# Transformer block on one core: the projection of the batch three ahead moves to the third and fourth head steps, its normalisation to the first

## The chip, the core and the metric

The kernel runs on one core of one Trainium2 chip. The metric is the device time of one execution in microseconds (us); the time before is the median of three runs. A core has five engines that run side by side and wait for each other by semaphores: TensorE (PE in the profile, its weight loads PEld), VectorE (DVE), ScalarE (ACT), GpSimd (POOL) and SyncE (SP), which here only issues DMAs.

## What is computed

The reference is one transformer block over 16 batches of 256 tokens of width 128, with 16 attention heads of width 8. In short:

```python
mod = (silu(c) @ wmod).reshape(16, 6, 1, 128)      # shifts, scales and gates per batch
h = layernorm(x) * (1 + ca) + sa
q, k, v = h @ w_q.T, h @ w_k.T, h @ w_v.T          # 16 heads of 8
q, k = rope(q), rope(k)
att = softmax(q @ k.T / sqrt(8))
x = x + ga * (att @ v @ w_o.T)
h = layernorm(x) * (1 + cb) + sb
h = relu(s0 * (concat(h, -h) @ K0)) * 2            # K0, K1, K2 hold +1 and -1; 512 wide
h = relu(s1 * (h @ K1)) * 2
x = x + gb * (s2 * (h @ K2))
```

## The kernel before

A prologue prepares batches 0 to 2. Then come 16 iterations, one for each batch b, and behind them the feed-forward part in eight groups of two batches. This case is about the iterations. One iteration has 16 head steps, h = 0 to 15, and all engines walk through the same numbering, each in its own program order. Iteration 0 is written out, 1 to 8 are a loop of two turns with four iterations each, 9 to 15 are written out again.

In head step h PE does these things in this order:

- `shifted_scores` (L1048): the scores of head h of batch b with the row maximum subtracted inside the product. They go to one of two PSUM banks `S2`; ACT turns them into exponentials (`exps`, L512). The scores of head h may be written only when the exponential of head h-2 is done.
- `scores_for_max` (L1025): the scores of head (h + 7) mod 16 of the next batch (from h = 9 on: of the one after it), whose maximum DVE takes (`maximum`, L710). There are three banks `S1`. Heads 13 and 15 share one, so the scores of head 15 (step 8) wait for the maximum of head 13 (step 6), and head 1 of the next batch (step 10) waits for the maximum of head 15 (step 8).
- In some steps, pieces of other stages. `weigh_values` (L1060) multiplies exponentials and values: for batch b-1 in steps 0 and 1, for b in steps 4, 6, 8, 9, 13 and 15. `turn_y` (L1072) in steps 3 and 7, `turn_y_back` (L1078) in step 10 and `project_out` (L1087) in step 15 finish batch b-1. `turn_max` (L1036) in step 11 turns the maxima of batch b+1 for ACT's `copy_mt` (MROW, L530).
- The preparation of batch b+3: `turn_x` (L988) transposes the normalised tokens in step 7, `project_qk` (L1003) projects q and k in step 8, and `project_v` (L1013) projects v in step 11.

ACT's share of the preparation is `normalise` (XH, L480, two instructions) in step 4 and `modulate` (HT, L496) in step 7. DVE's is `turn_qk` (TURNED, L702) in step 8. Behind `turn_qk` come four DMAs that SP issues (`swap`, L280), then five additions and subtractions of GpSimd (`rotate_and_split`), and six more DMAs of SP (`whole_stack`, L269) that write the stack `ST` of batch b+3. PE reads that stack for the first time in step 9 of iteration b+1.

SP works strictly in the order of its program, which in iteration b is: clear the maximum rows of b+3 (L285), the four swap DMAs of b+3, the DMA of the maximum rows of b+1 (`max_rows`, L274, which waits for ACT's MROW), and the six stack DMAs of b+3. PE needs the maximum rows in step 0 of iteration b+1.

DVE also has `normalise_y` (RDEN and YN, L734 and L736) in steps 4 and 7, which PE waits for in step 7 (`turn_y` writes the same bank again) and in step 10; `split_max` (NPART) in step 8; `add_attention` in step 15; and the statistics of batch b+4 at the start of an iteration.

Three tables set which head step each of these stands in; in each engine's own program a piece stands behind that step's scores, exponential or maximum.

Of the kernel before, what the change touches and what calls it, by code (L numbers as in the profile page):

```python
# [23 lines left out]
LEAD = 7  # L24


PE_AT = dict(values=(4, 6, 8, 9, 13, 15), turn_x=7, qk=8, v=11, turn_max=11, turn_y0=3, turn_y1=7, turn_y_back=10, out=15)
ACT_AT = dict(normalise=4, modulate=7, copy_v=13, copy_ot0=9, copy_ot1=1, copy_mt=11, copy_yt=10)
FIRST_AT = dict(turn=2, blocks=(6, 7, 10, 11))
DVE_AT = dict(y0=4, y1=7, turn=8, split=8, add=15)  # L30


class Batch:
# [36 lines left out]
def adaln_block(nc: bass.Bass, x, wq, wk, wv, wo, rope, eye, c_t, wmod, k0, k1, k2, scales, gate_rows, out):  # L70
# [6 lines left out]
    with ctx:  # L77
# [393 lines left out]
        def _(act):  # L471
# [3 lines left out]
            def normalise(b):  # L475

                wait(act, ln_ready, b.count(1, 1))
                wait(act, xT_ready, b.count(1, 0))
                for t in range(TILES):
                    ins = act.activation(XH[:, t, :], X[:, at(b), t, :], ACT.Identity,  # L480
                                         bias=LN[:, 3, t:t + 1], scale=LN[:, 1, t:t + 1])
                ins.then_inc(xhat_ready, 1)
# [8 lines left out]
            def modulate(b):  # L491

                wait(act, xT_ready, b.count(1, 1))
                if b.known == 0:
                    act.wait_ge(mod_step, 2)
                act.activation(HT[:, :], PA[:, 0:SEQ], ACT.Identity, bias=col(MOD, 0, b),  # L496
                               scale=col(MOD, 1, b)).then_inc(hT_ready, 1)

            def copy_v(b):
                wait(act, v_ready, b.count(1, 1))  # L500
                wait(act, pv_ready, b.count(4, -4 * (RING - 1)))
                if b.known is not None and b.known < RING:
                    act.wait_ge(ones_set, b.known + 1)
                act.activation(VS[b.slot][:, :, :, 0:HEAD_DIM],
                               projection_bank(b, "v")[:, 0:SEQ].rearrange("p (t h d) -> p t h d", t=TILES, h=HEADS),
                               ACT.Copy).then_inc(v_copied, 1)
# [7 lines left out]
            def copy_ot(b, half):  # L514
                wait(act, pv_ready, b.count(4, 2 * half + 2))
                wait(act, y_turned, b.count(2, 0))
                act.activation(OTS[:, 2 * half:2 * half + 2, :], OT[:, :, :],  # L517
                               ACT.Copy).then_inc(ot_copied, 1)

            def copy_yt(b):  # L520
                wait(act, yT_ready, b.count(1, 1))
                wait(act, o_ready, b.count(1, 0))
                act.activation(YT[:, :], PB[:, 0:SEQ], ACT.Copy).then_inc(yT_copied, 1)
# [8 lines left out]
            def iteration(b):  # L532
                tail, prep = b.plus(-1), b.plus(3)
                for h in range(HEADS):
                    if b.exists():
                        exps(b, h)
                    if tail.exists():
                        if h == ACT_AT["copy_ot1"]:
                            copy_ot(tail, 1)
                        if h == ACT_AT["copy_yt"]:  # L540
                            copy_yt(tail)
                    if prep.exists():
                        if h == ACT_AT["normalise"]:
                            normalise(prep)
                        if h == ACT_AT["modulate"]:
                            modulate(prep)
                        if h == ACT_AT["copy_v"]:
                            copy_v(prep)
                    if b.exists() and h == ACT_AT["copy_ot0"]:
                        copy_ot(b, 0)  # L550
# [81 lines left out]
        def _(dve):  # L632
# [64 lines left out]
            def turn_qk(b):  # L697
                wait(dve, k_ready, b.count(1, 1))
                wait(dve, sum_ready, b.count(1, 0))
                wait(dve, part1, b.count(1, 0))  # L700
                qk = PA[:, :].rearrange("p (a t) -> p a t", a=2).unsqueeze(2).to_broadcast([LANES, 2, 2, SEQ])
                dve.tensor_tensor(TURNED[:, :, :].rearrange("p a (r t) -> p a r t", r=2), qk,  # L702
                                  ROPE[:, :, :].rearrange("p a (r t) -> p a r t", r=2), ALU.mult).then_inc(turned_k, 1)
# [9 lines left out]
            def split_max(b):  # L713
                wait(dve, max_ready, b.count(HEADS, HEADS))
                wait(dve, mT_ready, b.count(1, 0))
                if b.known == 0:
                    dve.wait_ge(npart_set, 1)
                nm = NMAX[:, b.pair]
                part = NPART[:, :, :].rearrange("p t (a c n) -> p t a c n", a=2, c=SLOTS)
                dve.tensor_copy(part[:, :, :, 0, :], nm).then_inc(mpart_step, 1)  # L720
                wait(dve, mpart_step, b.count(3, 1))
                dve.tensor_tensor(NREST[:, :, :, :], nm, part[:, :, :, 0, :], ALU.subtract).then_inc(mpart_step, 1)
                wait(dve, mpart_step, b.count(3, 2))
                dve.tensor_copy(part[:, :, :, 1, :], NREST[:, :, :, :]).then_inc(mpart_step, 1)
                wait(dve, mpart_step, b.count(3, 3))
                dve.tensor_tensor(part[:, :, :, 2, :], NREST[:, :, :, :], part[:, :, :, 1, :],
                                  ALU.subtract).then_inc(mparts_ready, 1)

            def normalise_y(b, t):
                wait(dve, y_turned, b.count(2, t + 1))  # L730
                if t == 0:
                    wait(dve, yT_ready, b.count(1, 0))
                y = PB[:, :].rearrange("p (h c) -> p h c", c=32)
                dve.reciprocal(RDEN[:, t, :], y[:, :, HEAD_DIM]).then_inc(rden_ready, 1)  # L734
                wait(dve, rden_ready, b.count(2, t + 1))
                dve.tensor_tensor(YN[:, t, :].rearrange("p (h d) -> p h d", d=HEAD_DIM), y[:, :, 0:HEAD_DIM],  # L736
                                  RDEN[:, t, :].unsqueeze(2).to_broadcast([LANES, HEADS, HEAD_DIM]),
                                  ALU.mult).then_inc(y_normed, 1)

            def add_attention(b):  # L740
                wait(dve, o_ready, b.count(1, 1))
                xs = X[:, at(b), :, :] if b.known is not None else X[:, at(b), :, :].rearrange("p o t e -> p (o t) e")
                dve.tensor_tensor(xs, PA[:, 0:SEQ].rearrange("p (t e) -> p t e", t=TILES), xs,
                                  ALU.add).then_inc(x1_ready, 1)

            def iteration(b):
# [4 lines left out]
                for h in range(HEADS):  # L751
# [7 lines left out]
                    if tail.exists():  # L759
                        if h == DVE_AT["y0"]:  # L760
                            normalise_y(tail, 0)
                        if h == DVE_AT["y1"]:
                            normalise_y(tail, 1)
                        if h == DVE_AT["add"]:
                            add_attention(tail)
                    if prep.exists():
                        if h == DVE_AT["turn"]:
                            turn_qk(prep)
                    if b.plus(1).exists() and h == DVE_AT["split"]:
                        split_max(b.plus(1))  # L770
# [197 lines left out]
        def _(pe):  # L968
# [96 lines left out]
            def turn_y(b, t):  # L1065
                if t == 0:
                    wait(pe, ot_copied, b.count(2, 2))
                    wait(pe, mT_copied, b.capped(2))
                else:
                    wait(pe, y_normed, b.count(2, 1))  # L1070
                for q in range(HEADS // QUAD):
                    ins = pe.transpose(PB[:, q * LANES:(q + 1) * LANES], OTS[:, q, t * LANES:(t + 1) * LANES], EYE[:, :])  # L1072
                ins.then_inc(y_turned, 1)
# [17 lines left out]
            def iteration(b):  # L1091
                tail, prep = b.plus(-1), b.plus(3)
                for h in range(HEADS):
# [6 lines left out]
                    if tail.exists():  # L1100
                        if h in (0, 1):
                            weigh_values(tail, 3, h)
                        if h == PE_AT["turn_y0"]:
                            turn_y(tail, 0)
                        if h == PE_AT["turn_y1"]:
                            turn_y(tail, 1)
                        if h == PE_AT["turn_y_back"]:
                            turn_y_back(tail)
                        if h == PE_AT["out"]:
                            project_out(tail)  # L1110
                    if b.exists() and h in PE_AT["values"]:
                        step = PE_AT["values"].index(h)
                        weigh_values(b, step // TILES, step % TILES)
# [208 lines left out]
```

## Time and profile before

| | before |
|---|---|
| median of three runs | 393.4 us (391.92 to 397.38) |
| the profiled execution's own time | 395.45 us |
| its span, first to last instruction | 393.7 us |
| mean granted clock of TensorE | 0.949 |
| PE busy | 355.6 us, 90% |
| DVE busy | 303.7 us, 77% |
| ACT busy | 241.7 us, 61% |
| POOL busy | 152.8 us, 39% |

The span is what the trace shows, from the first to the last instruction; the execution's own time is a little more. Busy shares are means over stages with different limits, so what a change is worth must be read from the stage that it touches. The first 45 us are the prologue, the 16 iterations take the time from there to about 290 us, and the feed-forward part the rest.

### The profile page before, as it was taken

How to read it: one execution, taken by the hardware profiler on the slowest of the kernel's cores; microseconds unless marked ns; L12 is line 12 of the kernel's file. 1: busy time of each engine (PE TensorE's matmuls, PEld its weight loads, DVE VectorE, ACT ScalarE, POOL GpSimd, SP SyncE). 2: the span in 40 equal slices, each digit the busy share in tenths (PEclk: the TensorE clock that was granted, in tenths of full speed). 3: DMA queues.
4: the chain of work that ended last, by engine and by line, in shares of the span. 5: the costliest groups of instructions: out<-in, count | busy, mean ns of one | idle time of the engine just before them, and what ended most of it. 6: DMA issues, size and time to landing. Idle time of an engine off the chain costs nothing.

```text
span 393.7 us, 9061 instructions
## 1 busy us (share of the span) xinstructions
PE 355.6 (90%) x2937; PEld 197.3 (50%) x2937; DVE 303.7 (77%) x693; ACT 241.7 (61%) x479; POOL 152.8 (39%) x221
## 2 busy tenths in 40 slices
PE   3664898989999999999899999798999999999995
PEld 3531333444444444444345444233458888888883
DVE  2699876889898898898898898988355667766652
ACT  3200375767886887887687887668664455454542
POOL 7648116174373472572562661801302112222100
PEclk9966578999999999999999999979999999999998
DMA  6917102331341332332332323300000000000001
GB/s 186 280 48 209 35 16 67 76 89 48 99 100 35 96 84 60 93 81 66 95 83 66 90 71 85 82 7 6 5 0 2 27 27 0 27 27 27 27 12 43
DMA packets 39533, 25.31 MB, mean 64 GB/s; under 512 B 4032, under 2 KB 39120, under 8 KB 39376
## 3 DMA queue, kind: packets, MB, share of 16 engines
q1 hardware_dynamic: 39504, 24.93, 24.0%
q8 instruction: 17, 0.28, 0.3%
q14 instruction: 12, 0.10, 0.1%
HBM read 4.99 MB, written 2.11 MB: 18 GB/s over the span
## 4 chain that ended last, share of the span: by engine, by line
PE 56%; issue 12%; POOL 9%; DVE 8%; DMA 5%; ACT 5%; SPq 3%; ACTq 0%; POOLq 0%; DVEq 0%
PE OT L1060 9%; PE S L1048 9%; PE S L1165 8%; PE S L1166 8%; PE S L1025 3%; DVE NMAX L710 3%; PE PB L1072 3%; DMA ST<-QKP 3%; ACT PT L512 2%; PE S L1155 2%; PE PB L1174 2%; SPq L280 2%; POOL QKP L379 2%; PE PA L1003 2%; PE PB L1175 2%
## 5 line engine op out<-in xcount | busy, mean ns | idle before, releaser
L512 ACT ACTIVATE PT<-S 128x512 f32<-128x512 f32 x256 | 145.8, 597 | 50.8 <-PE S L1048 48.5
L710 DVE TENSOR_REDUCE NMAX<-S 128x2 f32<-128x512 f32 x256 | 164.2, 686 | 13.1 <-PE S L1025 11.1
L1025 PE MATMUL S<-ST 64*128 64x256 bf16 x512 | 98.4, 291 | 7.8 <-DVE NMAX L710 3.9
L1048 PE MATMUL S<-ST 64*128 64x256 bf16 x512 | 93.7, 282 | 6.3 <-DMA ST<-MROW 3.8
L1060 PE MATMUL OT<-PT,VS 128*32 128x256 f32 x1024 | 83.7, 401 | 0.5 <-ACT PT L512 0.5
L1048 PEld LDWEIGHTS S<-ST 64*128 64x128 bf16 x512 | 32.4, 96 | 76.0 <-issue 40.3
L840 DVE SCALAR_TENSOR_TENSOR LO<-S,HI 128x512 fp32r<-128x512 f32 x64 | 41.7, 687 | 34.8 <-ACT HI L588 33.9
L588 ACT ACTIVATE HI<-S 128x512 fp32r<-128x512 f32 x60 | 32.9, 605 | 37.8 <-PE S L1166 37.8
L352 POOL TENSOR_TENSOR QK<-TURNED,SWAPPED 128x512 f32<-128x512 f32 x13 | 16.5, 1273 | 100.8 <-DMA SWAPPED<-TURNED 100.8
L1165 PE MATMUL S<-HI,W 128*128 128x512 f32 x128 | 51.6, 403 | 0.0
L1166 PE MATMUL S<-LO,W 128*128 128x512 f32 x128 | 50.4, 394 | 0.0
L1025 PEld LDWEIGHTS S<-ST 64*128 64x128 bf16 x512 | 30.2, 96 | 20.3 <-DVE NMAX L710 12.9
L454 POOL TENSOR_TENSOR FHLO<-FH,FHHI 128x512 fp32r<-128x512 f32 x8 | 10.3, 1291 | 63.4 <-DVE FHHI L822 63.4
L1060 PEld LDWEIGHTS OT<-PT,VS 128*32 128x32 f32 x1024 | 20.6, 109 | 28.0 <-issue 20.6
L1165 PEld LDWEIGHTS S<-HI,W 128*128 128x128 f32 x128 | 24.0, 188 | 5.4
L1166 PEld LDWEIGHTS S<-LO,W 128*128 128x128 f32 x128 | 24.1, 188 | 5.2
L702 DVE TENSOR_TENSOR TURNED<-PA,ROPE 128x1024 f32<-128x1024 f32 x13 | 15.9, 1224 | 11.8 <-PE PA L1003 11.8
L517 ACT ACTIVATE OTS<-OT 128x512 f32<-128x512 f32 x32 | 19.1, 597 | 9.1 <-PE OT L1060 8.2
L1072 PE MATMUL PB<-EYE,OTS 128*128 128x128 f32 x128 | 21.3, 290 | 2.1 <-ACT OTS L517 1.3
L379 POOL TENSOR_TENSOR QKP<-QK,QKP 128x512 bf16<-128x512 f32 x16 | 19.5, 1220 | 2.3
L1072 PEld LDWEIGHTS PB<-EYE,OTS 128*128 128x128 f32 x128 | 13.8, 143 | 9.7 <-ACT OTS L517 5.2
L480 ACT ACTIVATE XH<-X,LN 128x128 f32<-128x128 f32 (+1 forms) x32 | 13.9, 483 | 7.4 <-POOL LN L346 7.4
(117 smaller groups left out, 459.8 us busy)
## 6 DMA issues: line engine op xcount, KB each, us to landing
ST<-QKP SPq DMA_DIRECT2D x96, 128.0 KB, 2.5
SWAPPED<-TURNED SPq DMA_DIRECT2D x52, 64.0 KB, 2.0
out<-OUT SPq DMA_DIRECT2D x8, 256.0 KB, 2.1
X<-in_x SPq DMA_DIRECT2D x1, 1024.0 KB, 8.3
GA<-gate_rows SPq DMA_DIRECT2D x1, 1024.0 KB, 5.1
ST<-MROW SPq DMA_DIRECT2D x16, 64.0 KB, 2.0
ST<-NOROW SPq DMA_DIRECT2D x12, 64.0 KB, 2.1
ROPE<-in_rope SPq DMA_DIRECT2D x1, 512.0 KB, 5.3
```

The costliest lines, as they stand in the source:

```text
L379: pool.tensor_tensor(QKP[b.pair][:, :, 1, :], QK[:, :, :], QKP[b.pair][:, :, 0, :], ALU.subtract).then_inc(part2, 1)
L512: act.activation(PT[:, h % (2 * QUAD), :, :], S2[h % 2][:, :, :], ACT.Exp).then_inc(exp_ready, 1)
L517: act.activation(OTS[:, 2 * half:2 * half + 2, :], OT[:, :, :], ACT.Copy).then_inc(ot_copied, 1)
L588: act.activation(HI[layer][:, kb, :], layer_bank(g, layer, kb), ACT.Relu).then_inc(hi_ready, 1)
L710: dve.tensor_reduce(NMAX[:, b.pair, :, h % 2, h // 2], S1[s1_bank(h)][:, :, :], AX.X, ALU.max, negate=True).then_inc(max_ready, 1)
L840: dve.scalar_tensor_tensor(LO[layer][:, kb, :], layer_bank(g, layer, kb), 0.0, HI[layer][:, kb, :].bitcast(f32), ALU.max, ALU.subtract).th ...
L1025: ins = pe.matmul(S1[s1_bank(h)][:, t, :], rows[:, 0, t * LANES:(t + 1) * LANES], rows[:, 1, :], start=True, stop=True)
L1048: ins = pe.matmul(S2[h % 2][:, t, :], rows[:, 1, t * LANES:(t + 1) * LANES], rows[:, 0, :], start=True, stop=True)
L1060: ins = pe.matmul(OT[32 * c:32 * c + 32, quad % 2, :], VS[b.slot][:, t, h, :], PT[:, h % (2 * QUAD), t, :], start=(t == 0), stop=(t == TIL ...
L1072: ins = pe.transpose(PB[:, q * LANES:(q + 1) * LANES], OTS[:, q, t * LANES:(t + 1) * LANES], EYE[:, :])
L1165: pe.matmul(layer_bank(g, 1, f), w, HI[0][:, kb, :], start=(kb == 0), stop=False)
L1166: ins = pe.matmul(layer_bank(g, 1, f), w, LO[0][:, kb, :], start=False, stop=(kb == BLOCKS - 1))
```

## The change

The tables are changed and nothing else. In iteration b, for batch b+3: ACT's `normalise` moves from step 4 to step 0 and `modulate` from step 7 to step 2; PE's `turn_x` moves from step 7 to step 2 and `project_qk` from step 8 to step 3; DVE's `turn_qk` moves from step 8 to step 3. `project_v` and its copy stay in steps 11 and 13, and the instruction order on GpSimd and SP is the same.

```diff
-PE_AT = dict(values=(4, 6, 8, 9, 13, 15), turn_x=7, qk=8, v=11, turn_max=11, turn_y0=3, turn_y1=7, turn_y_back=10, out=15)
-ACT_AT = dict(normalise=4, modulate=7, copy_v=13, copy_ot0=9, copy_ot1=1, copy_mt=11, copy_yt=10)
+PE_AT = dict(values=(4, 6, 8, 9, 13, 15), turn_x=2, qk=3, v=11, turn_max=11, turn_y0=3, turn_y1=7, turn_y_back=10, out=15)
+ACT_AT = dict(normalise=0, modulate=2, copy_v=13, copy_ot0=9, copy_ot1=1, copy_mt=11, copy_yt=10)
 FIRST_AT = dict(turn=2, blocks=(6, 7, 10, 11))
-DVE_AT = dict(y0=4, y1=7, turn=8, split=8, add=15)
+DVE_AT = dict(y0=4, y1=7, turn=3, split=8, add=15)
```

On ACT, in one of the written-out iterations, the program before reads as follows. PT are the exponentials, one for each head step; XH is `normalise`, HT is `modulate`, and the OTS behind four PT is the copy for batch b-1 in step 1, so the first three of these four PT belong to the iteration before.

```order
L512 ACTIVATE PT<-S 128x512 x4
L517 ACTIVATE OTS<-OT 128x512
L512 ACTIVATE PT<-S 128x512 x3
L480 ACTIVATE XH<-X,LN 128x128 x2
L512 ACTIVATE PT<-S 128x512 x3
L496 ACTIVATE HT<-PA,MOD 128x256
L512 ACTIVATE PT<-S 128x512 x2
```

The same place in the changed kernel:

```order
L512 ACTIVATE PT<-S 128x512 x3
L480 ACTIVATE XH<-X,LN 128x128 x2
L512 ACTIVATE PT<-S 128x512
L517 ACTIVATE OTS<-OT 128x512
L512 ACTIVATE PT<-S 128x512
L496 ACTIVATE HT<-PA,MOD 128x256
L512 ACTIVATE PT<-S 128x512 x7
```

XH now stands ahead of the OTS copy, and XH, OTS and HT all lie within the first three head steps.

On DVE, in a written-out iteration, NMAX are the maxima, one for each head step, BN and MEANVAR the statistics of batch b+4, RDEN and YN `normalise_y`, and TURNED is `turn_qk`. Before:

```order
L642 BN_STATS BN<-X 128x6 x2
L710 TENSOR_REDUCE NMAX<-S 128x2
L646 BN_AGGR MEANVAR<-BN 128x2 x2
L710 TENSOR_REDUCE NMAX<-S 128x2 x4
L734 RECIPROCAL RDEN<-PB 128x16
L736 TENSOR_TENSOR YN<-PB,RDEN 128x128
L710 TENSOR_REDUCE NMAX<-S 128x2 x3
L734 RECIPROCAL RDEN<-PB 128x16
L736 TENSOR_TENSOR YN<-PB,RDEN 128x128
L710 TENSOR_REDUCE NMAX<-S 128x2
L702 TENSOR_TENSOR TURNED<-PA,ROPE 128x1024
```

In the changed kernel:

```order
L642 BN_STATS BN<-X 128x6 x2
L710 TENSOR_REDUCE NMAX<-S 128x2
L646 BN_AGGR MEANVAR<-BN 128x2 x2
L710 TENSOR_REDUCE NMAX<-S 128x2 x3
L702 TENSOR_TENSOR TURNED<-PA,ROPE 128x1024
L710 TENSOR_REDUCE NMAX<-S 128x2
L734 RECIPROCAL RDEN<-PB 128x16
L736 TENSOR_TENSOR YN<-PB,RDEN 128x128
L710 TENSOR_REDUCE NMAX<-S 128x2 x3
L734 RECIPROCAL RDEN<-PB 128x16
L736 TENSOR_TENSOR YN<-PB,RDEN 128x128
L710 TENSOR_REDUCE NMAX<-S 128x2
```

TURNED stands in front of both pairs of RDEN and YN and of the maxima of steps 4 to 8, where before it stood behind them.

## Rows read from the trace of the kernel before

**Rows 1.** The page, busy time and share of the span of one engine.

```profile
PE 355.6 (90%) x2937; PEld 197.3 (50%) x2937; DVE 303.7 (77%) x693; ACT 241.7 (61%) x479; POOL 152.8 (39%) x221
```

**Rows 2.** Busy by iteration: length, PE, PEld, DVE, ACT, POOL; granted clock, DMA share, GB/s.

```profile
62.34:79.36 17.02, 16.05 (x154) 7.49 (x155) 13.75 (x30) 11.91 (x24) 7.45 (x11) 0.90 0.29 71
...
155.50:170.38 14.88, 14.56 (x157) 6.85 (x155) 13.60 (x31) 11.93 (x24) 7.51 (x11) 1.00 0.32 79
...
sum 183.31, PE 175.81 PEld 81.72 DVE 163.58 ACT 142.77 POOL 89.22; mean PE 14.65 PEld 6.81 DVE 13.63 ACT 11.90 POOL 7.44
```

**Rows 3.** Waits: who waited for whom, total us, times, longest us.

```profile
PE S L1025 <- DMA ST<-QKP: 3.9, 3, 2.3
...
PE S L1048 <- DMA ST<-MROW: 3.8, 4, 1.9
```

**Rows 4.** Timeline of iterations 0 and 1: start, us, engine, line, operation, [idle before].

```profile
56.34 2.60 SPq L280 DMA_DIRECT2D SWAPPED<-TURNED  x4
...
57.42 0.41 ACT L530 ACTIVATE MROW<-PB 128x256 bf16<-128x256 bf16 x1
...
58.98 0.59 SPq L274 DMA_DIRECT2D ST<-MROW  x1
...
62.34 0.39 PE L1048 MATMUL S<-ST 64*128 64x256 bf16 x2 [1.90 <-DMA ST<-MROW]
```

**Rows 5.** Chain of waits in iteration 6: start, us, what.

```profile
155.98 0.57 PE OT L1060 x8
...
156.87 0.61 PE OT L1060 x8
...
157.51 0.61 ACT OTS L517
...
158.16 0.66 PE PB L1072 x4
...
159.67 0.51 ACT XH L480 x2
...
160.44 0.59 ACT PT L512
...
163.25 1.06 PE PA L1003 x4
```

**Rows 6.** Timeline of iterations 5 and 6, ACT and DVE.

```profile
151.37 4.28 DVE L710 TENSOR_REDUCE NMAX<-S 128x2 f32<-128x512 f32 x7
...
156.01 0.60 ACT L512 ACTIVATE PT<-S 128x512 f32<-128x512 f32 x1 [0.89 <-PE S L1048]
...
156.50 0.69 DVE L710 TENSOR_REDUCE NMAX<-S 128x2 f32<-128x512 f32 x1
...
159.83 0.25 DVE L734 RECIPROCAL RDEN<-PB 128x16 f32<-128x16 f32 x1
...
160.31 1.96 DVE L710 TENSOR_REDUCE NMAX<-S 128x2 f32<-128x512 f32 x3
...
162.53 0.56 ACT L496 ACTIVATE HT<-PA,MOD 128x256 f32<-128x256 f32 x1 [0.43 <-PE PA L988]
...
164.35 1.23 DVE L702 TENSOR_TENSOR TURNED<-PA,ROPE 128x1024 f32<-128x1024 f32 x1 [0.90 <-PE PA L1003]
```

**Rows 7.** Busy time by stretch, where the granted clock is low.

```profile
65.00:67.00 2.00, 2.00 (x16) 1.03 (x12) 1.29 (x2) 1.47 (x3) 2.00 (x2) 0.50 0.28 70
...
256.00:262.00 6.00, 5.98 (x45) 1.91 (x46) 4.68 (x11) 3.80 (x8) 0.00 (x0) 0.53 0.04 11
```

**Rows 8.** Timeline: feed-forward weights, PE at the last stack, and a prologue subtraction.

```profile
27.38 0.69 DVE L886 TENSOR_TENSOR QKP<-REST,QKP 128x512 bf16<-128x512 f32 x1
...
251.41 2.05 POOL L436 TENSOR_SCALAR W<-U,SIGN 128x2048 fp32r<-128x2048 uint8 x1
...
251.58 2.42 DVE L828 TENSOR_TENSOR WDIFF<-U 128x512 f32<-128x512 uint8 x1
...
255.38 0.60 PE L1025 MATMUL S<-ST 64*128 64x256 bf16 x2 [2.28 <-DMA ST<-QKP]
```

## The prediction

> **What bounds the kernel now.** I read the page first: PE is busy 90% of the span [rows 1]. Then the busy times by stretch, one stretch per iteration [rows 2]. Iterations 1 to 12, the full ones, take 183.31 us, 15.28 each, with PE busy 14.65 and DVE 13.63 of that. An even iteration takes 14.88, PE busy 14.56. So in this stage PE has next to nothing to give, and DVE follows closely: its turn of q and k waits 0.90 us for PE's projection in each iteration [rows 6], which nearly fills it up. Third, the waits [rows 3]: PE stood 3.9 us for the stack (three times) and 3.8 us for the maximum rows (four times). Fourth, the timeline at the worst of these [rows 4]: ACT has MROW at 57.83 (57.42 + 0.41), but SP is still issuing the four swap DMAs until 58.94, sends the maximum rows at 58.98, and PE stands until 62.34. Last, the clock [rows 7]: behind this stop of 1.90 us, and behind the one of 2.28 us at 255.38 [rows 8], the granted clock is 0.50 and 0.53, the lower level of 1.2 GHz.
>
> So the kernel loses in two ways that the change touches: rare stops at DMAs, with a slow clock behind the two longest, and the small waits inside an even iteration.
>
> **What the change adds or removes.** No instruction is added. Five pieces move up within an iteration.
>
> **1. The DMA stops go.** The turn starts 8.85 us behind step 0 now (164.35 - 155.50) [rows 2, 6]. It will start at about 5.2 (step 2 below), 3.65 earlier. The swap DMAs then end long before MROW, so the maximum rows leave at once: in rows 4 at 57.9 for 58.98, 1.1 earlier. GpSimd's five operations end 3.65 earlier too. The stack DMAs still stand behind the maximum rows on SP, but those are out by then. The stack, which PE needs one iteration later in step 9, gains some 3 us, more than the longest of its waits (2.3). The 1.90 us stop loses at least 1.1. The slow clock behind it lies in iteration 1 (17.02 at clock 0.90 against 14.88 [rows 2]); that and the other stops of iterations 1 to 12 are part of the 183.31 and go when step 3 replaces that number.
>
> **2. The first half of an even iteration gets waits.** Time t runs from PE's step 0 (155.50). ACT starts the first exponential at 0.51 [rows 6]. From then it has, in order, exponential 0.55, XH 0.77 (159.67 to 160.44), exponential 0.55, OTS 0.50, exponential 0.55, HT 0.56 [rows 5, 6]; the 0.55 is a third of 1.66, or 0.59 less overlap. The sum puts the end of HT at 3.99. PE's own work to that point: two steps with weighed values of 0.89 (155.98 to 156.87), two bare pairs of 0.32 (0.89 - 0.57), turn_x at about 0.22, turn_y at 0.59 to 0.66 [rows 5]: 3.3. So PE waits 0.75 in all: for the second exponential, for OTS and for HT. The projection (1.06) runs from 4.05, and the turn starts at 5.2. In the kernel before the projection ends at 8.81 (163.25 + 1.06 - 155.50), and the work to there is 3.3 + 1.06 + 3 x 0.89 + 2 x 0.32 + 0.66 = 8.33, so it loses 0.48 over the same pieces. Net: 0.3 slower.
>
> **3. DVE falls behind in steps 4 to 8.** Behind the projection PE has only five light steps, 3 x 0.89 + 2 x 0.32 + 0.6 = 3.9 us. DVE has the turn 1.2, a maximum 0.65, RDEN and YN 0.48 (159.83 to 160.31), three maxima 1.96, RDEN and YN 0.55, a maximum 0.65: 5.5 us [rows 6]. The two maxima that share a bank decide. Head 13's ends at 5.2 + 1.2 + 0.65 + 0.48 + 1.31 = 8.85. PE wants that bank in step 8, at 5.1 + 0.89 + 0.32 + 0.89 + 0.32 + 0.6 = 8.15. It waits 0.7. Head 15's ends at 10.7 and PE wants it in step 10 at 10.6, 0.1 more. In steps 9 to 15 DVE catches up: seven maxima, the addition and the statistics take 5.13 (151.37 to 156.50) [rows 6] while PE needs about 5.9, and PE's wait for a maximum of 0.25 in step 13 goes, since DVE is early there. Step 8's wait is partly one with what ACT already cost. Both together: step 10 starts at 10.55 to 10.7, where it was 9.7 (8.81 + 0.89); the remainder is 0.2 shorter. Net of 2 and 3: an even iteration goes from 14.88 to 15.45 to 15.75; I take 15.55, and 15.25 for the four written-out ones, which are 0.3 shorter before as well. Twelve iterations: 8 x 15.55 + 4 x 15.25 = 185.4, for 183.31. **Plus 2.1.**
>
> **4. Iteration 0 and the end.** Iteration 0 loses 1.1 to 1.9 of its stop; I take 1.6, since the landing took over 3 us there (58.98 to 62.2) and a quieter queue may do it sooner. **Minus 1.6.** At 255.38 the last stack was late by 2.28, but DVE was busy with the feed-forward weights then (WDIFF 2.42 from 251.58) and would have held PE in step 10 anyway [rows 8]. What is left is DVE's idle time behind it, about 1.2, under half clock. WDIFF ran beside GpSimd's conversion W (2.05 from 251.41); a subtraction of that size took 0.69 at 27.38, with GpSimd idle. The changed kernel starts the conversion 3.6 earlier, so WDIFF runs alone. The rows bound its gain by 0 and 1.7; I take 0.8, as the bytes differ. **Minus 2.0** for the end.
>
> The Trainium skill (SBUF — State Buffer, Who interferes with whom) says that a DVE instruction with two SBUF inputs contends with a GpSimd instruction that reads SBUF. By that rule the whole 1.7 is such a wait and the sum falls by 0.9 more; by the middle taken here it does not.
>
> **Sum.** 2.1 - 1.6 - 2.0 = -1.5. The profiled execution took 395.45, so its like would take 394.0. It lies 2 us above the median of the three; from the median, 393.4 - 1.5 = 391.9, and I say 392.
>
> **The rivals.** *The lag of DVE does not bite.* If PE's small waits overlap, and DVE's lag uses up the three banks without stopping PE, an even iteration stays at 14.9: 8 x 14.9 + 4 x 14.65 = 177.8, minus 5.5, with step 4 minus 9.1: 384.3. For it speaks that both engines keep the same work, and DVE has 1.3 us of slack in 14.88 [rows 2]. Against it: the shared bank is a hard order.
>
> *The lag bites harder (slower).* One mechanism: the turn in step 3 starts later than 5.2, as ACT's queue there holds XH, OTS and HT, and everything of DVE behind it shifts with it. Each 0.1 us on an iteration is 1.2 us in all. At 16.2 the twelve take 8 x 16.2 + 4 x 15.9 = 193.2, plus 9.9, with step 4: 399.7. It ends above the time before from about 15.75 on. For it: DVE's maxima of steps 0 to 3 end at 3.7 (159.83 less one maximum), so it idles 1.5 where it idled 0.90, and what a later turn adds is idle time of the engine that then runs behind.
>
> *The stops stay.* The DMAs are late for a reason of their own (a slow landing), and only the waits of steps 2 and 3 are added: 393.4 + 2 to 6, some 397. Against it: 3 us more room than before.
>
> *The clock falls.* The new waits of up to 0.7 would have to bring the lower clock, as 1.90 and 2.28 did [rows 7, 8]; one such stretch costs under 2.1 (17.02 - 14.88 [rows 2]). PE stays over 90% busy, so I give it little.
>
> **How the numbers follow.** The forecast, DMA stops off and an even iteration at 15.3 to 15.9, has 0.50 and a range of 388 to 397. The lag that does not bite has 0.20, 382 to 388; a little over half of it lies below 385.5, 2% under the median. The lag that bites harder has 0.18, 397 to 405, more than half of it above 401.3. Stops that stay 0.08, the clock 0.04. Two per cent is about what a measurement of this kernel can tell from no change. This gives faster 0.13, same 0.74, slower 0.13. The range that leaves out 2 in 10 is 384.5 to 401.
>
> **What would show it.** PE's waits for ST<-QKP and ST<-MROW fall from 7.7 us to under 1.5, and the granted clock stays at the upper level around 65 and 256. The stretches of iterations 5 to 8 read 15.3 to 15.9. DVE waits 1.2 to 2 for the projection in step 3. PE shows a wait for a maximum (S <- DVE NMAX) in steps 8 or 10 and one for HT in step 3, in every iteration. WDIFF reads well below 2.42. I am wrong if the even iteration stays under 15.1, or if the turn starts later than 5.6 behind step 0.

## The result and the profile after

The changed kernel is slower by 5.0%. The median of its four runs is 417.63 us, for 393.55 before; two of the four were disturbed, and the ratio of 1.050, with a 95% interval of 1.033 to 1.068, is that of the other two (411.28 and 416.54). Measured again beside another set of runs of the kernel before it gave 1.047 (1.041 to 1.053). I had forecast 392 and a range of 384.5 to 401.

The profiled execution took 411.28, its span is 409.5, 15.8 more than before. The page of the changed kernel, beside [rows 1]:

```profile
PE 363.8 (89%) x2937; PEld 197.2 (48%) x2937; DVE 318.9 (78%) x693; ACT 241.1 (59%) x479; POOL 152.6 (37%) x221
```

DVE executes the same 693 instructions and is busy for 15.2 us more. That is the line to stop at: no instruction was added, so some must have become longer. The busy times by stretch, one iteration each from step 0 to step 0, beside [rows 2], for iterations 6, 7, 9 and 13 (counted from 0; by this count the iteration that starts at 155.50 in the kernel before, called iteration 6 at [rows 5, 6], is iteration 7):

```profile
146.32:163.50 17.18, 15.48 (x158) 6.83 (x155) 15.43 (x31) 11.96 (x24) 7.57 (x11) 1.00 0.28 70
163.50:180.61 17.11, 15.48 (x159) 6.82 (x155) 15.45 (x31) 11.96 (x24) 7.56 (x11) 1.00 0.27 69
197.72:212.95 15.23, 14.61 (x159) 6.38 (x155) 13.72 (x32) 11.71 (x24) 4.92 (x9) 1.00 0.25 64
265.22:278.91 13.69, 12.74 (x149) 5.30 (x146) 12.96 (x28) 10.66 (x20) 2.96 (x4) 1.00 0.18 46
```

An even iteration, one of the loop without a stop at a DMA or a slow clock, takes 17.1 us, where it took 14.88, and DVE is busy 15.4 of it, where it was 13.6. Iteration 9 stands out: it takes 15.23 and DVE's 13.72. Now the waits of the changed kernel (who waited for whom; total, times, longest):

```profile
PE PB L1036 <- DVE NPART L726: 13.6, 11, 3.1
...
PE S L1025 <- DVE NMAX L710: 7.3, 24, 0.8
...
PE S L1048 <- DMA ST<-MROW: 1.3, 1, 1.3
```

PE's waits for the stack are gone and the one for the maximum rows that is left is 1.3, as forecast [rows 3]. In their place PE waits 13.6 us for NPART, the last of the four small instructions of `split_max`: 3.1 of it in the prologue, where the kernel before waits 3.7, and 1.0 to 1.1 in each of ten iterations, where before there is no such wait. Iteration 6 in the timeline shows why, DVE and GpSimd only:

```profile
151.32 1.22 DVE L702 TENSOR_TENSOR TURNED<-PA,ROPE 128x1024 f32<-128x1024 f32 x1 [1.33 <-PE PA L1003]
...
156.63 0.18 DVE L720 CAST NPART<-NMAX 128x32 bf16<-128x32 f32 x1
156.70 1.26 POOL L352 TENSOR_TENSOR QK<-TURNED,SWAPPED 128x512 f32<-128x512 f32 x1 [7.10 <-DMA SWAPPED<-TURNED]
156.85 1.16 DVE L722 TENSOR_TENSOR NREST<-NMAX,NPART 128x32 f32<-128x32 f32 x1
...
157.92 1.27 POOL L352 TENSOR_TENSOR QKP<-TURNED,SWAPPED 128x512 bf16<-128x512 f32 x1
158.05 1.18 DVE L724 CAST NPART<-NREST 128x32 bf16<-128x32 f32 x1
...
159.26 0.19 DVE L726 TENSOR_TENSOR NPART<-NREST,NPART 128x32 bf16<-128x32 f32 x1
```

NREST works on 32 elements a partition. It takes 0.19 us in the kernel before and 1.16 here, and it ends (158.01) when GpSimd's first operation ends (157.96). The cast behind it takes 1.18 for 0.18 and ends with GpSimd's second. Both GpSimd operations started just before the DVE instruction that they cover. Per iteration that is 1.97 us of DVE, in 10 of the 13 iterations that prepare a batch. The three others are 0, 2 and 9. In iteration 0 DVE has no RDEN and YN yet, so its split begins 4.24 us behind the turn and not 5.3, and ends before GpSimd starts. In 2 and 9 GpSimd starts 6.64 and 6.48 behind the turn, for 5.3 to 5.4 in the others; in iteration 9 the four swap DMAs were slow to issue, 3.76 us for 2.57, so GpSimd started after the split:

```profile
203.88 3.76 SPq L280 DMA_DIRECT2D SWAPPED<-TURNED  x4
207.86 0.18 DVE L720 CAST NPART<-NMAX 128x32 bf16<-128x32 f32 x1
208.08 0.19 DVE L722 TENSOR_TENSOR NREST<-NMAX,NPART 128x32 f32<-128x32 f32 x1
...
209.11 1.27 POOL L352 TENSOR_TENSOR QK<-TURNED,SWAPPED 128x512 f32<-128x512 f32 x1 [8.20 <-PE S L1048]
```

This gave the theory for the experiments, called collision (C) in the expectations: the earlier turn brings GpSimd's operations onto DVE's split, and they shut out two of its instructions. Its rival is lag (L): the lost time comes from the waits that the forecast itself named, ACT's queue in steps 0 to 3 and DVE behind PE in steps 4 to 8, only larger.

### The profile page after: what moved, and what is told of

It reads as the page before. It is cut to its first block, busy times and chain, and to the rows that moved or that the text cites. A ratio compares the mean times of both kernels' runs of the same rounds, so it can differ in the third digit from the quotient of the medians.

```text
span 409.5 us, 9061 instructions
## 1 busy us (share of the span) xinstructions
PE 363.8 (89%) x2937; PEld 197.2 (48%) x2937; DVE 318.9 (78%) x693; ACT 241.1 (59%) x479; POOL 152.6 (37%) x221
## 4 chain that ended last, share of the span: by engine, by line
PE 50%; DVE 26%; issue 11%; ACT 9%; DMA 1%; POOL 1%; ACTq 1%; DVEq 0%; SPq 0%; POOLq 0%
DVE NMAX L710 13%; PE S L1165 7%; PE S L1166 7%; PE OT L1060 7%; PE S L1048 6%; PE S L1025 4%; PE PA L1003 4%; DVE NPART L724 3%; DVE NREST L722 3%; ACT PT L512 3%; PE PA L1087 3%; ACT HT L496 2%; PE S L1155 2%; PE PB L1174 2%; PE PB L1175 2%
## 5 line engine op out<-in xcount | busy, mean ns | idle before, releaser
L512 ACT ACTIVATE PT<-S 128x512 f32<-128x512 f32 x256 | 148.4, 598 | 67.6 <-PE S L1048 66.2
L1025 PE MATMUL S<-ST 64*128 64x256 bf16 x512 | 99.1, 287 | 7.8 <-DVE NMAX L710 7.3
L1048 PE MATMUL S<-ST 64*128 64x256 bf16 x512 | 95.7, 279 | 1.7 <-DMA ST<-MROW 1.3
L1048 PEld LDWEIGHTS S<-ST 64*128 64x128 bf16 x512 | 31.4, 95 | 74.5 <-issue 43.2
L1025 PEld LDWEIGHTS S<-ST 64*128 64x128 bf16 x512 | 29.5, 96 | 25.2 <-DVE NMAX L710 23.1
L530 ACT ACTIVATE MROW<-PB 128x256 bf16<-128x256 bf16 x16 | 6.2, 384 | 21.5 <-PE PB L1036 21.5
```

The lines of the kernel that those rows point to most:

```text
L512: act.activation(PT[:, h % (2 * QUAD), :, :], S2[h % 2][:, :, :], ACT.Exp).then_inc(exp_ready, 1)
L1025: ins = pe.matmul(S1[s1_bank(h)][:, t, :], rows[:, 0, t * LANES:(t + 1) * LANES], rows[:, 1, :], start=True, stop=True)
L1048: ins = pe.matmul(S2[h % 2][:, t, :], rows[:, 1, t * LANES:(t + 1) * LANES], rows[:, 0, :], start=True, stop=True)
```

## Experiments

All compare with runs of the kernel before on the same chip (medians of 394.7 to 395.4). Lines of the helpers shift by a few where code was added. Iterations are read from the timeline, from one step 0 to the next, in the loop.

**Hold GpSimd until the split is done.** In the changed kernel:

```diff
                 wait(pool, part3, b.count(1, 0))
+                if b.known not in (0, 1, 2):
+                    wait(pool, mparts_ready, b.count(1, -1))
                 rotated(b, QK[:, :, :]).then_inc(sum_ready, 1)
```

> The changed kernel, with one wait more on GpSimd: its five operations for batch b+3 start only when DVE's split of the maxima in step 8 is done. Theory C (collision): in the changed kernel GpSimd's operations fall on two small DVE instructions of the split (NREST, L722, and the second NPART, L724) and hold them up by about 1 us each, in every iteration. C expects both back at 0.19 and 0.18 us, an even iteration of about 15.1 us where it was 17.1, no wait for the stack, and a span of 385 to 390 us. Theory L (lag): the 2.2 us come from the waits of the forecast, ACT's queue in steps 0 to 3 and DVE behind PE in steps 4 to 8, which this edit leaves in place. L expects the iteration to stay at 16.8 to 17.3 and the span at 407 to 412.

Measured: 392.68 us, ratio 0.995 (0.992 to 0.997), span 391.5. Its timeline, GpSimd and DVE at the split of iteration 6, and busy time of iteration 7:

```profile
148.97 0.19 DVE L724 TENSOR_TENSOR NREST<-NMAX,NPART 128x32 f32<-128x32 f32 x1
149.19 0.18 DVE L726 CAST NPART<-NREST 128x32 bf16<-128x32 f32 x1
149.41 0.19 DVE L728 TENSOR_TENSOR NPART<-NREST,NPART 128x32 bf16<-128x32 f32 x1
149.77 1.27 POOL L352 TENSOR_TENSOR QK<-TURNED,SWAPPED 128x512 f32<-128x512 f32 x1 [7.78 <-DVE NPART L728]
```

```profile
153.90:169.36 15.46, 14.92 (x159) 6.55 (x156) 13.74 (x31) 11.71 (x24) 7.58 (x11) 1.00 0.31 78
```

The change's tables are untouched and 18 us of the span are gone, by one wait more. The iteration is 15.46, a little above the 15.1 expected, and the span 1.5 above the range expected. Theory L falls for the large part: what the early turn costs by itself is 15.46 less 14.9, not 2.2.

**Six tiny additions ahead of GpSimd's work.** The same delay without any link to DVE, again in the changed kernel:

```diff
                     wait(pool, swapped, b.count(64, -2 * 64))
+                    for n in range(6):
+                        pool.tensor_tensor(TINY[n][:, :], CONST[:, 1, 0:2], CONST[:, 2, 0:2], ALU.add)
```

> The changed kernel with six tiny additions (128x2) on GpSimd between the landing of the swapped rows and its five operations, about 0.9 us in all, and no wait on DVE. Theory C says that in the changed kernel the split comes 5.31 us behind the turn and GpSimd's start 5.38, by two chains of fixed length. With 0.9 more, GpSimd starts behind the split: NREST and NPART under 0.4 us, an even iteration of about 15.5, a span of 390 to 395, though GpSimd has more work than in the changed kernel. If some other cost of the early turn were the cause, the span would stay at 407 to 415.

Measured: 392.86 us, ratio 0.993 (0.991 to 0.996), span 392.1, an iteration of 15.46. In the timeline the tiny additions lie beside the split, and the large operation behind it:

```profile
150.04 0.96 POOL L361 TENSOR_TENSOR TINY<-CONST 128x2 f32<-128x2 f32 x6 [6.83 <-DMA SWAPPED<-TURNED]
150.20 0.23 DVE L725 TENSOR_TENSOR NREST<-NMAX,NPART 128x32 f32<-128x32 f32 x1
150.47 0.18 DVE L727 CAST NPART<-NREST 128x32 bf16<-128x32 f32 x1
150.68 0.21 DVE L729 TENSOR_TENSOR NPART<-NREST,NPART 128x32 bf16<-128x32 f32 x1
150.96 1.27 POOL L353 TENSOR_TENSOR QK<-TURNED,SWAPPED 128x512 f32<-128x512 f32 x1
```

Useless work of 0.96 us on GpSimd makes the changed kernel some 5% faster (392.86 for the 414.24 of its repeat, below, which ran on another chip). Even the tiny additions leave a mark, 0.23 for 0.19.

**The collision put into the kernel before.** Two needless additions on GpSimd, started at the end of the turn, where GpSimd is otherwise idle:

```diff
                 if b.plus(3).exists():
+                    wait(pool, turned_k, b.plus(3).count(1, 1))
+                    for n in range(2):
+                        pool.tensor_tensor(SPARE[n][:, :], ROPE[:, 0, :], ROPE[:, 1, :], ALU.add)
                     rotate_and_split(b.plus(3))
```

> The kernel before, with two needless additions of 128x512 on GpSimd in each iteration, started when DVE's turn of q and k is done, so that they lie on the split of the maxima; GpSimd is idle there otherwise, and nobody reads their result. Theory C expects NREST (L722) and NPART (L724) at about 1.2 us each, an even iteration of about 16.9 where it is 14.9, and a span of 412 to 420. Theory L expects 393 to 396, since the order of PE, ACT and DVE is that of before.

Measured: 434.61 us, ratio 1.100 (1.097 to 1.104), span 434.9, an iteration of 18.8: twice the effect expected. NREST and NPART are 1.27 and 1.17, as expected. The rest is in PE's rows and in the clock behind them:

```profile
150.71 2.48 POOL L397 TENSOR_TENSOR SPARE<-ROPE 128x512 f32<-128x512 f32 x2 [3.76 <-DVE TURNED L706]
150.76 1.27 DVE L726 TENSOR_TENSOR NREST<-NMAX,NPART 128x32 f32<-128x32 f32 x1
152.06 1.17 DVE L728 CAST NPART<-NREST 128x32 bf16<-128x32 f32 x1
...
153.52 0.28 PE L1040 MATMUL PB<-EYEB,NPART 128*128 128x128 bf16 x2 [1.58 <-DVE NPART L730]
...
157.16 1.22 PE L1091 MATMUL PA<-WOG,YT 128*128 128x128 f32 x4
```

```profile
152.00:154.00 2.00, 0.48 (x4) 0.22 (x4) 1.93 (x4) 0.35 (x2) 1.20 (x1) 1.00 0.42 103
154.00:156.00 2.00, 1.94 (x16) 0.61 (x14) 2.00 (x5) 1.66 (x4) 1.21 (x1) 0.74 0.24 57
156.00:158.00 2.00, 2.00 (x16) 1.29 (x12) 1.65 (x3) 1.09 (x2) 1.86 (x3) 0.50 0.00 0
```

PE stands for 1.58 us, its busy time from 152 to 154 is 0.48, and behind that the granted clock is 0.50, the level of 1.2 GHz; four matmuls of `project_out` take 1.22 there instead of 0.71. Here this happens in each of the 13 iterations that prepare a batch.

**Half the dose.** One addition for two, in the kernel before.

> The kernel before with one needless addition on GpSimd at the split instead of two: half the dose. If each addition holds up one DVE instruction, NREST (L722 of before) reads about 1.2 us and the NPART behind it 0.18. DVE is then 1.1 us later in every iteration; with two additions PE waited 1.58 us for the maxima and its clock fell to 0.5 behind that in each iteration, 3.9 us in all. With one, PE's wait is about 0.6 and the clock should hold, so 0.7 to 1.3 us an iteration, a span of 402 to 410. If the cost were in proportion to the two additions' 41 us, the span would be 414.

Measured: 400.0 us, ratio 1.015 (1.008 to 1.022), span 396.4, an iteration of 15.88, 1.0 above the kernel before; the span is below the range expected. NREST is 1.27 and the cast behind it back at 0.18. PE waits 0.59 and the mean clock is 0.961:

```profile
151.02 1.26 POOL L397 TENSOR_TENSOR SPARE<-ROPE 128x512 f32<-128x512 f32 x1 [3.69 <-DVE TURNED L706]
151.06 1.27 DVE L726 TENSOR_TENSOR NREST<-NMAX,NPART 128x32 f32<-128x32 f32 x1
152.37 0.18 DVE L728 CAST NPART<-NREST 128x32 bf16<-128x32 f32 x1
...
152.83 0.29 PE L1040 MATMUL PB<-EYEB,NPART 128*128 128x128 bf16 x2 [0.59 <-DVE NPART L730]
```

So one addition holds up one instruction, and costs 1.0; the second costs 2.9, as PE's wait grows from 0.59 to 1.58 and the clock falls behind it. The span grew by less than 12 times 1.0, and the stops at the DMAs are nearly gone: this run's list of waits has 0.3 for the maximum rows and none of PE for the stack, where the kernel before has 3.8 and 3.9. The turn stands in step 8 here, as before, so they go too where only the iteration is longer.

**Fills for reads.** As with two additions, but one tiny addition (128x2) and two fills:

```diff
+                    pool.tensor_tensor(TINY[:, :], CONST[:, 1, 0:2], CONST[:, 2, 0:2], ALU.add)
+                    for n in range(2):
+                        pool.memset(SPARE[n][:, :], 0.0)
```

> As the run with two additions, but GpSimd does one tiny addition and then two fills (memset, 128x1024, 0.95 us each), which read nothing from SBUF. Two forms of theory C: if any work of GpSimd holds up DVE, NREST and NPART are as long as with the additions and the span is over 410. If only GpSimd's reads hold up a DVE instruction with two SBUF inputs (SBUF - State Buffer, Who interferes with whom, in the Trainium skill), NREST stays at 0.19; NPART is a cast from SBUF to SBUF and by the same section can still be held up in a two-port mode, so 1 us an iteration at most, span 393 to 406. Theory L expects 393 to 396 for both.

Measured: 425.0 us, ratio 1.077 (1.072 to 1.081), an iteration of about 18.2. The time is in the range of the first form (a span over 410), but the rows fit the second in kind, with the cast held up far longer than it said (1 us at most):

```profile
164.31 0.20 DVE L728 TENSOR_TENSOR NREST<-NMAX,NPART 128x32 f32<-128x32 f32 x1
164.40 1.84 POOL L399 MEMSET SPARE<- 128x1024 f32 x2
164.54 1.73 DVE L730 CAST NPART<-NREST 128x32 bf16<-128x32 f32 x1
...
166.56 0.28 PE L1042 MATMUL PB<-EYEB,NPART 128*128 128x128 bf16 x2 [1.06 <-DVE NPART L732]
```

The iteration after it, busy time and clock from 184 to 190, behind the next such wait:

```profile
184.00:190.00 6.00, 5.65 (x38) 2.49 (x38) 5.11 (x12) 2.88 (x6) 3.85 (x4) 0.59 0.19 47
```

NREST, with two SBUF inputs, starts 0.09 ahead of the fills, so this run doesn't test whether a fill in progress would hold it up. The cast is tested: it took 1.73 us and ended at 166.27, after both fills (166.24). Here GpSimd read nothing. So this cast from SBUF to SBUF is shut out by GpSimd's writes alone, and by a second fill right behind the first. The Trainium skill (SBUF — State Buffer, Who interferes with whom) says that a cast can enter a mode that uses both ports, and that DVE then contends with GpSimd; the trace agrees that the cast is held up, with 1.73 us for 0.18, though no row here shows the mode.

The iteration grew by 3.3 us for 1.55 of DVE. PE waits only 1.06 for NPART here, about as long as in the changed kernel, and yet its granted clock falls to 0.50 behind that wait in 11 of the 13 iterations (mean clock 0.901). The length of the wait alone thus doesn't decide whether the clock falls; what does, these runs leave open.

**How much of the change is good?** The places of the five pieces, all others as before (numbers are head steps; each ratio is to runs of the kernel before on the same chip):

| normalise | turn_x, modulate | projection, turn | us | ratio | iteration |
|---|---|---|---|---|---|
| 4 | 7 | 8 (before) | 393.4 to 395.4 | 1 | 14.88 |
| 0 | 7 | 8 | 394.39 | 0.994 (0.990 to 0.998) | 14.82 |
| 0 | 5 | 6 | 392.58 | 0.993 (0.990 to 0.995) | 15.15 |
| 2 | 4 | 5 | 401.78 | 1.017 (1.014 to 1.020) | 16.06 |
| 0 | 3 | 4 | 389.35 | 0.986 (0.981 to 0.991) | 15.13 |
| 0 | 2 | 3 (changed) | 414.24 | 1.047 (1.041 to 1.053) | 17.11 |

The fourth row:

> The same five pieces, two steps later than in the changed kernel: normalise in step 2, modulate and turn_x in step 4, projection and turn in step 5. The turn then starts about 6.8 us behind step 0 and GpSimd about 12.2, when the split, at about 10.5, is over; GpSimd is done before the next one. Theory C expects NREST and NPART short, an even iteration of 14.8 to 15.2, the waits for stack and maximum rows gone, a span of 380 to 388. Theory L expects an iteration between that of before and that of the changed kernel, about 16, and a span of 398 to 404.

The collision is absent there (NREST 0.19), but the iteration is 16.06, a miss: normalise in step 2 stands ahead of the exponential of head 3, for which PE waits in step 4, and HT comes late behind it. The timeline of that kernel, iteration 6:

```profile
146.09 0.87 ACT L480 ACTIVATE XH<-X,LN 128x128 f32 x2
...
147.50 0.64 PE L1060 MATMUL OT<-PT,VS 128*32 128x256 f32 x8 [0.75 <-ACT PT L512]
...
149.30 0.70 PE L1003 MATMUL PA<-HT,WQ 128*128 128x256 f32 x2 [0.46 <-ACT HT L496]
```

The second row, one part of the change alone:

> The kernel before with one part of the change: normalise in step 0 for 4, all else as before. The turn stays in step 8 and GpSimd's operations where they were, so theory C expects no collision; OTS is 0.35 us later, but the exponentials of steps 4 to 6 come sooner: an even iteration of 14.8 to 15.1, stops at the DMAs as before, span 390 to 396. If ACT's queue in the first steps is the cost, as theory L has it, the iteration grows by 0.3 to 0.5 and the span to 398 to 400.

Normalise in step 0 costs nothing: even iterations are 14.82 to 14.88, where the kernel before has 14.81 to 14.95. The stops at the DMAs stay (4.3 us for the stack in its waits). So XH at the front of ACT's queue is not a loss by itself; HT, which stands in step 7 here, is not tested by this run.

The third row:

> The five pieces between the kernel before and the changed one: normalise in step 0, turn_x and modulate in step 5, projection and turn in step 6. The run with the turn in step 5 lost its time at normalise in step 2, where XH stood in front of the exponential of head 3 that PE needs in step 4; in step 0 ACT is idle before its exponential. Theory C with this: the turn starts about 7.3 us behind step 0 and GpSimd about 12.7, behind the split, so NREST and NPART stay short; the even iteration is 14.8 to 15.1, and the waits for stack and maximum rows are gone: span 384 to 389, so 1 to 2.5% faster than before. Theory L (every earlier place costs by lag): an iteration of 15.5 to 16.2 and a span of 394 to 402.

The iteration is 15.15, a little above the range, and the gain 0.7% instead of 1 to 2.5%. The fifth row:

> One step later than the changed kernel: normalise in step 0, turn_x and modulate in step 3, projection and turn in step 4. The turn starts at about 5.9, GpSimd at about 11.3. Theory C: DVE's split lies at about 10 to 10.9, so GpSimd just misses it; NREST and NPART at 0.2, an iteration of 15.1 to 15.4, span 387 to 393. If DVE runs 0.5 us later than this sum, the end of the split is hit: NPART (L724) over 0.5 us in some iterations and a span of up to 400. Theory L: close to the changed kernel, 405 to 410.

This is the fastest kernel: 1.4% faster than the kernel before, and some 6% faster than the changed one, from which it differs by one head step. At its split in iteration 6:

```profile
148.16 0.19 DVE L722 TENSOR_TENSOR NREST<-NMAX,NPART 128x32 f32<-128x32 f32 x1
...
148.61 0.19 DVE L726 TENSOR_TENSOR NPART<-NREST,NPART 128x32 bf16<-128x32 f32 x1
149.09 1.27 POOL L352 TENSOR_TENSOR QK<-TURNED,SWAPPED 128x512 f32<-128x512 f32 x1 [7.35 <-DMA SWAPPED<-TURNED]
```

GpSimd misses the split by 0.29 us (148.80 to 149.09). It starts 5.37 behind the turn, as in the changed kernel; but one maximum and one pair of RDEN and YN now stand in front of the turn and no longer behind it, so the split begins 4.23 behind the turn and not 5.31. The last row is the changed kernel, measured again:

> The changed kernel itself, on the same chip and beside the same runs of the kernel before as the other three, for an interval. Both theories expect 405 to 421 us; theory C expects NREST and NPART at about 1.2 us in most iterations here too.

NREST is 1.15 to 1.18 and the cast behind it about 1.18 in ten iterations again; in iteration 0 GpSimd met the end of the split instead. Iterations 6 to 8 took 18.30, 19.28 and 19.04 here, with the granted clock at 0.50 in parts of them, which makes 5.3 us more than three of 17.1.

## Why the prediction was wrong

**Steps 1 and 4, the stops and the end, were right, and at the end too small.** The stops at the DMAs fell from 7.7 us to 1.3, and to 1.1 with the hold. With the collision taken out, the run with the hold lets the terms be read one by one. Up to step 0 of iteration 2 it is 2.84 us ahead of the kernel before (76.52 for 79.36); the forecast had 1.6 in iteration 0 and the slow clock of iteration 1 besides. Iteration 13 takes 15.13 for 17.42, so 2.3, where I had 2.0. In the changed kernel it takes 13.69, minus 3.7. WDIFF is 0.68 in both, for 2.42 before and below the 0.69 of the prologue's subtraction, so the whole 1.7 was GpSimd's conversion beside it. I had taken 0.8 of it; by the rule of the Trainium skill (SBUF — State Buffer, Who interferes with whom), weighed there, a DVE instruction with two SBUF inputs contends with a GpSimd one that reads SBUF, and the whole 1.7 is such a wait: that was the right size. The rest between the two runs goes with the clock: with the hold it is still at 0.57 from 257 to 261, behind PE waits of 0.54 and 0.24, while the changed kernel has the same two waits in that iteration and its clock stays at 1.00.

**Steps 2 and 3, ACT's queue and DVE's lag, had the right waits, but too large.** The changed kernel shows each of the waits named, in most iterations: PE 0.28 for HT in step 3, where I had 0.75 in all for ACT, 0.22 for a maximum in step 8, where I had 0.7, and DVE 1.33 for the projection; the turn starts 5.0 behind step 0 (I had 5.2). The run with the hold has the same two waits of PE, and still 15.46 for an even iteration, where I had 15.55, and 15.24 for 15.25 in the written-out ones. The rest of the growth lies in PE's busy time, 14.92 for 14.56, which my sum held fixed; that the iteration came out so near is thus in part luck. The run's time is 2.0 us below that of its runs of the kernel before, beside a forecast of 1.5 below.

**What failed was the cost of GpSimd's move in step 1, priced at nothing.** The prediction said: "GpSimd's five operations end 3.65 earlier too." It asked only what becomes ready sooner, and never what these five would then lie beside. The answer was in its own numbers. [Rows 6] gave DVE's instructions behind the turn, 1.2 + 0.65 + 0.48 + 1.96 + 0.55 + 0.65 = 5.5, which is where the split begins. The four swap DMAs with their landing bring GpSimd in after 5.4 (in the kernel before, in rows that I had not put down):

```profile
149.42 1.22 DVE L702 TENSOR_TENSOR TURNED<-PA,ROPE 128x1024 f32<-128x1024 f32 x1 [0.90 <-PE PA L1003]
...
154.80 1.27 POOL L352 TENSOR_TENSOR QK<-TURNED,SWAPPED 128x512 f32<-128x512 f32 x1 [7.18 <-DMA SWAPPED<-TURNED]
```

Two chains of nearly the same length start at the same event, so the collision is not a matter of chance. In the kernel before GpSimd follows the turn by 5.3 to 5.4 us in eight of 13 iterations and by 5.7 to 7.1 in the others; in the changed kernel it was 5.3 to 5.4 in all ten iterations that collided. And step 4 knew the mechanism, for WDIFF, and used it only as a gain elsewhere.

**The size.** From step 0 of iteration 2 to that of iteration 13, the eleven iterations take 186.18 us in the changed kernel (79.04 to 265.22), 166.29 before (79.36 to 245.65) and 169.27 with the hold (76.52 to 245.79). The collision is thus 16.9 of the 19.9 lost there. Nine of the eleven iterations had it. An even one takes 17.11 for 15.46 with the hold, so 1.65 of the 1.97 us of DVE pass through, and a written-out one 16.94 for 15.24, so 1.70: some 15 us in all. The other 1.9 are slow clock: iteration 10 took 18.39, as PE's clock fell behind a wait of 1.02, and iteration 2, which did not collide, 15.88, as the clock was still low behind the wait of 1.10 in iteration 1. The remaining 3.0 are the waits of steps 2 and 3 less the stops that went; the forecast, with seven iterations of 15.55 and four of 15.25, had 3.6 for them.

**The rivals.** None of mine was this one. The case to the slower side had the right engine, DVE, for another reason (a later turn), and ended at 399.7. That the clock falls came true in part: it fell twice in the profiled execution, in iterations 1 and 10, and four times in the repeat, where iterations 6 to 8 alone lost 5.3 us by it. It fell behind waits for NPART, which the forecast did not have.

## What to carry to other kernels

When a change moves work on one engine, list what it will then lie beside on every other engine, above all DVE and GpSimd beside each other, and not only what becomes ready sooner. If busy time grows on an engine whose instruction count did not, look for the small instructions that got long: their end times name the one that holds them up. Where two chains start at the same event, compare their lengths; one microsecond on GpSimd, one head step or one wait decided over 20 us here.

## What the runs showed of the hardware

- GpSimd additions of 128x512 held up a DVE subtraction of 32 elements with two SBUF inputs from 0.19 us to between 1.15 and 1.27, and an SBUF to SBUF cast from 0.18 to 1.18. In the profile such a wait is busy time of DVE, not idle time, and it is in no list of waits; GpSimd's own operations stayed at 1.27.
- Fills on GpSimd, which read nothing, held up the cast for 1.73 us, across the border of two fills. The cast of NMAX (L720), which starts just before GpSimd does, kept its 0.18.
- A DVE subtraction of 128x512 bytes took 2.42 us beside a GpSimd conversion of 2.05 us, and 0.68 alone.
- PE's granted clock fell to 0.50 behind waits of 1.58 us in each of 13 iterations (two additions), behind waits of 1.06 in 11 of 13 (two fills), and behind waits of 1.00 to 1.11 in 2 of 10 iterations of the changed kernel and 4 of 11 of its repeat. Waits of 0.59 with one addition left it at 1.00, but in the run with the hold it fell once behind waits of 0.54 and 0.24. With two additions the fall cost more than the wait: the second addition cost 2.9 us an iteration for 1.2 of DVE.
- The stops at the DMAs went with the earlier turn (0 to 2.4 us of PE's waits left in the runs with the turn in steps 3 to 6, for 7.7), and also with the turn in step 8 when the iteration was only longer (0.3 left at 15.88).
